# A preparation block spread over GpSimd and ScalarE, with part of the weight splitting moved into the first routing

**Profile.** The page is one execution under the profiler, slowest core; times in us unless marked ns, Lnnn a source line. Parts: engine busy times, 40 slices in busy tenths (PEclk is TensorE's granted clock), DMA queues, the critical chain, the costliest instruction groups (busy, mean ns, idle before and its releaser), DMA issues. The chain is left out here.

```text
span 1578.8 us, 43823 instructions
## 1 busy us (share of the span) xinstructions
PE 1436.3 (91%) x14442; PEld 1043.2 (66%) x14443; DVE 1207.7 (76%) x2664; ACT 980.8 (62%) x1464; POOL 459.8 (29%) x672
## 2 busy tenths in 40 slices
PE   1399999988999999999999997999999799799797
PEld 0289999974566666666666655999999544699443
DVE  7678888875788787887878863888888698587695
ACT  2266666642666666666666664666666399577597
POOL 1622122202122222222322212222112188222585
PEclk9999999996999999999999998999999899999899
DMA  5000000000000000000000000000000000000011
GB/s 235 1 2 0 0 0 0 0 1 1 2 2 2 1 0 0 0 0 0 0 0 1 2 2 2 1 0 0 0 0 0 1 1 1 1 1 0 8 47 54
DMA packets 9528, 14.41 MB, mean 9 GB/s; under 512 B 368, under 2 KB 8560, under 8 KB 8688
## 3 DMA queue, kind: packets, MB, share of 16 engines
q1 hardware_dynamic: 9456, 13.44, 2.3%
HBM read 9.25 MB, written 4.19 MB: 9 GB/s over the span
## 5 line engine op out<-in xcount | busy, mean ns | idle before, releaser
L1300 DVE TENSOR_REDUCE neg_max<-splat_fill_ps 128x2 f16<-128x512 f32 x512 | 334.0, 691 | 91.5 <-PE splat_fill_ps L1079 87.6
L1225 ACT ACTIVATE splat_probs<-splat_ring 128x1024 f32<-128x1024 f32 x256 | 248.2, 1021 | 98.0 <-PE splat_ring L1106 98.0
L864 ACT ACTIVATE zones_a_hidden<-zones_a_hidden_ps,gelu_scale 128x1024 f32<-128x1024 f32 x96 | 107.0, 1115 | 85.4 <-PE zones_a_hidden_ps L794 84.1
L864 ACT ACTIVATE zones_b_hidden<-zones_b_hidden_ps,gelu_scale 128x1024 f32<-128x1024 f32 x96 | 107.1, 1116 | 84.3 <-PE zones_b_hidden_ps L794 84.1
L1106 PE MATMUL splat_ring<-splat_queries,splat_keys 32*128 32x256 f32 x2048 | 153.0, 393 | 4.1 <-ACT splat_probs L1225 3.2
L1079 PE MATMUL splat_fill_ps<-splat_keys,splat_queries 32*128 32x256 bf16 x1024 | 146.7, 280 | 5.9 <-DVE neg_max L1300 3.1
L1120 PE MATMUL splat_mixed_ps<-splat_probs,values 128*32 128x256 f32 x2048 | 137.0, 385 | 0.4 <-ACT splat_probs L1225 0.4
L913 DVE SCALAR_TENSOR_TENSOR zones_a_hid_lo<-zones_a_hidden,unit_scale,zones_a_hid_hi 128x1024 f16<-128x1024 f32 x96 | 123.8, 1290 | 3.4
L913 DVE SCALAR_TENSOR_TENSOR zones_b_hid_lo<-zones_b_hidden,unit_scale,zones_b_hid_hi 128x1024 f16<-128x1024 f32 x96 | 123.6, 1288 | 3.4
L1106 PEld LDWEIGHTS splat_ring<-splat_queries,splat_keys 32*128 32x128 f32 x2048 | 99.9, 185 | 11.3 <-ACT splat_probs L1225 4.0
L133 POOL TENSOR_TENSOR splat_ended_shifted<-splat_ended_moments,eps 128x2 f32<-128x2 f32 x32 | 6.3, 197 | 343.9 <-DVE splat_ended_moments L127 343.9
(11 more groups left out here) (351 smaller groups left out, 3495.9 us busy)
## 6 DMA issues: line engine op xcount, KB each, us to landing
x_res<-rows SPq DMA_DIRECT2D x4, 1024.0 KB, 19.0
out<-x_res SPq DMA_DIRECT2D x16, 256.0 KB, 2.3
stage_a<-wa SPq DMA_DIRECT2D x1, 2048.0 KB, 8.8
stage_b<-wb SPq DMA_DIRECT2D x1, 2048.0 KB, 13.2
packed<-table SPq DMA_DIRECT2D x1, 840.0 KB, 4.4
```

What stands on the lines that cost most here:

```text
L864: nc.scalar.activation(hidden[k][:, :, :], hidden_ps[of][:, :, :], ACT.Gelu_apprx_tanh, scale=s.gelu_scale[:, :]).then_inc(gelu_done, 1)
L1225: nc.scalar.activation(probs[u % PROB_BUFFERS][:, :, :, :].rearrange("p h k i -> p (h k) i"), ring[u % 2][:, :, :], ACT.Exp).then_inc(exp_ ...
L1300: nc.vector.tensor_reduce(s.neg_max[:, tile, t:t + 2, GROUP * g + SPLATS], fill_ps[f % 2][:, :, :], AX.X, ALU.max, negate=True).then_inc(m ...
```

**Starting point.**

| Quantity | Value |
| --- | --- |
| Three runs | 1579.84, 1581.09, 1581.40 us, median 1581.09 |
| Profiled execution, its own time | 1580.55 us |
| Its span, first to last instruction | 1578.8 us |
| PE busy | 1436.3 us, 91% of the span |
| DVE busy | 1207.7 us, 76% |
| ACT busy | 980.8 us, 62% |
| POOL busy | 459.8 us, 29% |
| End of `start` to the first instruction of `route` | 66.2 to 66.5 us |
| End of `route` | 77.1 us |

**Computes.**

```python
x = x + 0.5 * _L0_ffn_ref(_layernorm(x), W1, b1, W2, b2, Wa, Wb)
x = x + _L0_attn_ref(_layernorm(x), splat_centers, ..., qkv_w, out_w)
x = x + 0.5 * _L0_ffn_ref(_layernorm(x), W1, b1, W2, b2, Wa, Wb)
x = x + 0.5 * _L1_ffn_ref(_layernorm(x), Win, bin_, W1, b1, W2, b2, Wout, bout)
x = x + _L1_attn_ref(_layernorm(x), W, b)
x = x + 0.5 * _L1_ffn_ref(_layernorm(x), Win, bin_, W1, b1, W2, b2, Wout, bout)
```

```python
pooled = x.mean(axis=1)
h = jnp.tanh(pooled @ W1 + b1)
probs = jax.nn.softmax(h @ W2 + b2, axis=-1)
top_p, top_i = jax.lax.top_k(probs, TOP_K)
...
z = jax.nn.gelu(x @ Wa[e]) @ Wb[e]
zone_outputs = zone_outputs + z * w[:, e, None, None]
```

**Patch.** Most of DVE's list between the Gaussian constants and the first row maximum leaves DVE. ACT takes the copies out of PSUM, the halved rows and the two biases; it also keeps `consts` in a new SBUF tile `wide`. POOL takes the spline constants and, from `wide`, the bias split and the assembly of `feature_bias`, with three new tiles `own_part`. DVE keeps the reduction `own_spline`, earlier in its list, and waits for the packed table only after it.

ACT now writes the scaled `stage_a` back in float32 and makes `wa_hi` from it in a second pass, so that `wa_lo` becomes a plain difference. A tanh on a spent column stands ahead of `sum_rows` in ACT's list. POOL makes its quarter of `wb_lo` after its fourth piece. DVE makes `wa_lo` and the other three quarters of `wb_lo` no longer in `start` but in the first `route`, at three places; `stage_a` and `stage_b` live until then. The second `route` has none of it. PE waits for one more semaphore, `knots_ready`, ahead of the `kept_bias` products.

```diff
--- before.py
+++ after.py
@@ -387,9 +387,12 @@
...
+        wide = sb("splatw_wide", [P, 2, P], F32)
+        own_part = [sb(f"splatw_own_part{i}", [P, 2, P], BF16) for i in range(BIAS_PARTS)]
...
@@ -427,13 +430,37 @@
...
-                pool.wait_ge(blank, 1)
+                pool.wait_ge(packed_loaded, 16)
+                pool.wait_ge(own_ready, 1)
+                pool_link = Chain(pool, pool_links)
+                for half in range(2):
+                    pool_link(nc.gpsimd.tensor_scalar(scaled[:, half, :], s.relu_scale[:, half, :],
+                                                      s.spline_bin[:, half:half + 1], None, ALU.mult))
+                pool_link(nc.gpsimd.tensor_tensor(s.relu_bias[:, :, :], scaled[:, :, :], s.knot_b1[:, :, :], ALU.add))
+                nc.gpsimd.tensor_scalar_mul(s.minus_bias[:, :, :], s.relu_bias[:, :, :], -1.0)
+                for half in range(2):
+                    for knot in range(CHUNK_KNOTS):
+                        last = nc.gpsimd.tensor_scalar(s.knot_sum[:, half, knot, :], s.own_spline[:, :],
+                                                       s.knot_w2[:, half, knot:knot + 1], None, ALU.mult)
+                last.then_inc(knots_ready, 1)
+
+                pool.wait_ge(consts_kept, 1)
+                pool_link(nc.gpsimd.tensor_copy(part[0][:, :, :], wide[:, :, :]))
+                pool_link(nc.gpsimd.tensor_tensor(rest[0][:, :, :], wide[:, :, :], part[0][:, :, :], ALU.subtract))
+                pool_link(nc.gpsimd.tensor_copy(part[1][:, :, :], rest[0][:, :, :]))
+                pool_link(nc.gpsimd.tensor_tensor(rest[1][:, :, :], rest[0][:, :, :], part[1][:, :, :], ALU.subtract))
+                pool_link(nc.gpsimd.tensor_copy(part[2][:, :, :], rest[1][:, :, :]))
+                for n in range(BIAS_PARTS):
+                    pool_link(nc.gpsimd.tensor_scalar(own_part[n][:, :, :], part[n][:, :, :], bias_row[:, n:n + 1],
+                                                      None, ALU.mult))
+                pool_link(nc.gpsimd.tensor_tensor(own_part[0][:, :, :], own_part[0][:, :, :], own_part[1][:, :, :],
+                                                  ALU.add))
+                nc.gpsimd.tensor_tensor(s.feature_bias[:, :, :], own_part[0][:, :, :], own_part[2][:, :, :], ALU.add)
                 for n in range(PIECES):
                     moments.power(pool, n)
-                    if n == 0:
-                        pool.wait_ge(high_ready, 1)
-                        nc.gpsimd.tensor_tensor(s.wb_lo[:, 0:LOW_SPLIT], s.stage_b[:, 0:LOW_SPLIT],
-                                                s.wb_hi[:, 0:LOW_SPLIT], ALU.subtract)
+                pool.wait_ge(high_ready, 1)
+                nc.gpsimd.tensor_tensor(s.wb_lo[:, 0:LOW_SPLIT], s.stage_b[:, 0:LOW_SPLIT], s.wb_hi[:, 0:LOW_SPLIT],
+                                        ALU.subtract)
 
...
@@ -449,6 +476,7 @@
                 pe.wait_ge(rows_ready, 1)
+                pe.wait_ge(knots_ready, 1)
...
@@ -479,20 +507,37 @@
...
                 nc.scalar.activation(log_temp[:, :], temp[:, :], ACT.Ln).then_inc(act_done, 1)
+                nc.scalar.activation(half_row[:, :], s.bout_row[:, :], ACT.Copy, scale=0.5).then_inc(rows_ready, 1)
+                nc.scalar.activation(s.wout4[:, :], s.wout4[:, :], ACT.Copy, scale=0.5)
+                nc.scalar.activation(s.attn1_bq[:, :], s.attn1_bqk[:, 0:1], ACT.Copy, scale=1.0 / math.sqrt(P))
+                act.wait_ge(transposed, 1)
+                nc.scalar.activation(s.wqk[:, :, :].rearrange("d k c -> d (k c)"), turned[:, 0:2 * P], ACT.Copy)
+                nc.scalar.activation(s.wv[:, :], turned[:, 2 * P:3 * P], ACT.Copy)
+                nc.scalar.activation(s.wo[:, :], turned[:, 3 * P:4 * P], ACT.Copy)
+                act.wait_ge(consts_ready, 1)
+                nc.scalar.activation(wide[:, :, :], consts[:, :, :], ACT.Copy).then_inc(consts_kept, 1)
+                act.wait_ge(bias_ready, 1)
+                for t in range(PAIR):
+                    nc.scalar.activation(s.half_bias[:, t, :], out_bias[:, :], ACT.Copy)
+
+                nc.scalar.activation(s.spline_b2[:, :], kept_bias[:, :], ACT.Identity, bias=s.spline_b2[:, :])
                 act.wait_ge(scale_ready, 1)
                 nc.scalar.activation(s.stage_b[:, :], s.stage_b[:, :], ACT.Copy,
                                      scale=scale[:, 1:2]).then_inc(scaled_ready, 1)
                 act.wait_ge(scaled_ready, 1)
                 nc.scalar.activation(s.wb_hi[:, :], s.stage_b[:, :], ACT.Copy).then_inc(high_ready, 1)
-                nc.scalar.activation(s.wa_hi[:, :], s.stage_a[:, :], ACT.Copy,
-                                     scale=scale[:, 0:1]).then_inc(high_ready, 1)
+                nc.scalar.activation(s.stage_a[:, :], s.stage_a[:, :], ACT.Copy,
+                                     scale=scale[:, 0:1]).then_inc(scaled_ready, 1)
+                act.wait_ge(scaled_ready, 2)
+                nc.scalar.activation(s.wa_hi[:, :], s.stage_a[:, :], ACT.Copy)
+
+                nc.scalar.activation(sig[:, :], sig[:, :], ACT.Tanh)
                 act.wait_ge(sums_done, 1)
                 nc.scalar.activation(s.sum_rows[:, :], sums_ps[:, :], ACT.Copy)
...
@@ -500,10 +545,7 @@
...
-                dve.wait_ge(packed_loaded, 16)
                 dve.wait_ge(masks_ready, 1)
-                nc.vector.tensor_scalar(temp[:, :], s.temperature[:, :], 0.1, 10.0,
-                                        ALU.max, ALU.min).then_inc(temp_ready, 1)
...
@@ -523,7 +565,11 @@
...
                 splat_link(nc.vector.tensor_copy(same_tile[:, :].rearrange("p (t r) -> p t r", t=FTILES),
                                            in_tile[:, :].unsqueeze(2).to_broadcast([P, FTILES, GROUP])))
-
+                nc.vector.tensor_reduce(s.own_spline[:, :], s.ident32[:, :].rearrange("p (j m) -> p m j", j=CHUNK_KNOTS),
+                                        AX.X, ALU.add).then_inc(own_ready, 1)
+                dve.wait_ge(packed_loaded, 16)
+                nc.vector.tensor_scalar(temp[:, :], s.temperature[:, :], 0.1, 10.0,
+                                        ALU.max, ALU.min).then_inc(temp_ready, 1)
                 dve.wait_ge(act_done, 2)
                 splat_link(nc.vector.tensor_scalar(c[:, :], s.deltas[:, :], sig[:, :], 0.2, ALU.mult, ALU.mult))
...
@@ -553,43 +599,6 @@
...
                 last.then_inc(wide_ready, 1)
-                dve.wait_ge(transposed, 1)
-                nc.vector.tensor_copy(s.wqk[:, :, :], turned[:, 0:2 * P].rearrange("d (k c) -> d k c", k=2))
-                nc.vector.tensor_copy(s.wv[:, :], turned[:, 2 * P:3 * P])
-                nc.vector.tensor_copy(s.wo[:, :], turned[:, 3 * P:4 * P])
-
-                dve.wait_ge(consts_ready, 1)
-                splat_link(nc.vector.tensor_copy(part[0][:, :, :], consts[:, :, :]))
-                splat_link(nc.vector.tensor_tensor(rest[0][:, :, :], consts[:, :, :], part[0][:, :, :], ALU.subtract))
-                splat_link(nc.vector.tensor_copy(part[1][:, :, :], rest[0][:, :, :]))
-                splat_link(nc.vector.tensor_tensor(rest[1][:, :, :], rest[0][:, :, :], part[1][:, :, :], ALU.subtract))
-                splat_link(nc.vector.tensor_copy(part[2][:, :, :], rest[1][:, :, :]))
-                splat_link(nc.vector.tensor_scalar(s.feature_bias[:, :, :], part[0][:, :, :], bias_row[:, 0:1], None,
-                                             ALU.mult))
...
-                spline_link(nc.vector.tensor_reduce(s.own_spline[:, :],
-                                             s.ident32[:, :].rearrange("p (j m) -> p m j", j=CHUNK_KNOTS),
-                                             AX.X, ALU.add))
...
-                spline_link(nc.vector.tensor_scalar_mul(s.wout4[:, :], s.wout4[:, :], 0.5))
-                nc.vector.tensor_scalar_mul(half_row[:, :], s.bout_row[:, :], 0.5).then_inc(rows_ready, 1)
-                nc.vector.tensor_scalar_mul(s.attn1_bq[:, :], s.attn1_bqk[:, 0:1], 1.0 / math.sqrt(P))
-                dve.wait_ge(bias_ready, 1)
-                for t in range(PAIR):
...
-                    nc.vector.tensor_copy(s.half_bias[:, t, :], out_bias[:, :])
...
-                nc.vector.tensor_tensor(s.spline_b2[:, :], kept_bias[:, :], s.spline_b2[:, :], ALU.add)
...
@@ -616,14 +625,9 @@
...
                     moments.statistics(dve, n)
-                dve.wait_ge(high_ready, 2)
-                nc.vector.scalar_tensor_tensor(s.wa_lo[:, :], s.stage_a[:, :], scale[:, 0:1], s.wa_hi[:, :],
-                                               ALU.mult, ALU.subtract)
-                nc.vector.tensor_tensor(s.wb_lo[:, LOW_SPLIT:], s.stage_b[:, LOW_SPLIT:], s.wb_hi[:, LOW_SPLIT:],
-                                        ALU.subtract)
-def route(nc, s, stage):
+def route(nc, s, stage, halves=False):
...
@@ -693,11 +697,16 @@
...
                 nc.vector.scalar_tensor_tensor(s.shift[:, :], s.mean[:, :], -1.0, s.rstd[:, :],
```

(12 more changed lines are left out.)

21 lines of the change are left out of this document (4 added, 17 removed).

**Outcome.** New time over old: 0.9894, so faster.

| Quantity | Before | After |
| --- | --- | --- |
| Median of the runs | 1581.21 us (1579.84 to 1581.40, 4 runs) | 1563.66 us (1563.14 to 1563.83, 4 runs) |
| Ratio, 95% interval | | 0.9894, 0.9881 to 0.9906 |
| Profiled execution, its own time | 1580.55 us | 1563.83 us |
| Its span | 1578.8 us | 1562.0 us |
| `shift` starts | 66.48 us | 49.72 us |

The kernel became 17.5 us faster by the medians. The two spans differ by 16.8 us, in three places: 16.76 us are won up to `shift`, 1.32 us are given back between `shift` and the first product, and 1.36 us come after it.

What follows compares the result with a forecast made beforehand. DVE's list ahead of the maxima and two long subtractions holding POOL were taken to bound the first 85 us. 1580.55 - 16.15 + 1.55 = 1565.95, plus 0.54 to the median, gives 1566.5 us; range 1561.5 to 1570.5.

Steps and rivals of the forecast that it cites:

- the early CAST: Rival at POOL's first fills: DVE's waiting CAST gets in between two fills, constants end 2.4 us earlier, 1564.1 us; chance 0.22.
- Part 1: DVE's list ahead of the row maxima: work leaves DVE, maxima start at 14.6 instead of 23.07, 8.5 us earlier.
- Part 2: Work ACT and POOL take over in the block: hidden, ACT with 7 us to spare, POOL's wide instructions with 2.7.
- Part 3: End of the block: without long subtractions holding POOL, its last piece and `shift` come 16.15 us earlier, 7.65 from the hold.
- Part 4: First routing: the subtractions moved there cost 1.55 us together.
- The rival of dear instructions: POOL's new instructions in the block cost more: wide ones up to +6.6 us, small ones +1.75; 1568 to 1575 us; chance 0.15.
- the slower one: Rival: POOL's chain in the block ends after 47.7, delaying the powers of all four pieces; about 1586 us; chance 0.02.
- the first term: First routing, `wa_lo` behind `shift`: the 4096-column subtraction ends after the logits are ready, costing 0.9 us.
- the second: First routing, next 1024 columns: 1.12 us of subtraction where DVE had little idle time, costing 0.65 us.
- the third: First routing, 2048 columns: 2.24 us within DVE's 2.42 us wait for PE, no cost, 0.2 us to spare.
- The rival of a clock that moves: Granted clock at stage changes behind 85 us falls or rises at another time: 2 us either way, 1564.5 to 1568.5; chance 0.06.
- a sign of being wrong: From the routing's end to the span's end: a distance changing by more than 2 us would show the forecast wrong.

Runs made afterwards that it cites:

- experiment 9: Changed kernel, but POOL waits for the end of each of its first three fills before issuing the next; 1561.98 us, 0.9878 of before.
- experiment 1: Changed kernel, but DVE makes `wa_lo` and three quarters of `wb_lo` at the end of the preparation block again; 1567.36 us, 0.9917 of before.
- experiment 3: Kernel before, with the two long subtractions cut into seven touching pieces of 1024 columns; 1580.22 us, 0.9996 of before.
- experiment 2: Changed kernel, but with the preparation back on DVE and the subtractions still in the routing; 1572.70 us, 0.9950 of before.
- experiment 8: Changed kernel without the early tanh that loads the table in the block; 1563.58 us, 0.9891 of before.
- experiment 11: Changed kernel with three fills behind the scales, the subtractions in other gaps, and no early tanh; 1559.82 us, 0.9871 of before.
- experiment 6: Changed kernel with DVE's subtractions in other gaps of the routing and of `zones`; 1561.57 us, 0.9878 of before.
- experiment 7: Changed kernel with three fills behind `feature_bias` and the subtractions in other gaps; 1561.79 us, 0.9879 of before.
- experiment 10: Changed kernel with three fills waiting for the scales, beside the statistics, and the subtractions in other gaps; 1558.93 us, 0.9861 of before.
- experiment 4: Kernel before, subtractions cut into seven pieces of 1024 columns, DVE waiting for each piece's end before issuing the next; 1575.76 us, 0.9971 of before.
- experiment 12: Changed kernel with only three fills moved behind a wait for the scales, beside the statistics; 1561.66 us, 0.9883 of before.
- experiment 5: Changed kernel with three of POOL's four fills moved behind `feature_bias`; 1563.04 us, 0.9889 of before.

**Why the prediction was right.**

The forecast was 1566.5 us and the result is 1563.66, inside the range, 2.84 us off. The time alone does not speak for the forecast's mechanism: it lies below the 1564.9 to 1568.5 us that the forecast gave itself, and nearer to the 1564.1 us of the early CAST. What tells them apart is the trace, with the maxima at 13.94 (14.6 forecast, 12.2 with an early CAST). Step by step, by the profiled executions; the last five rows add up to the sum, and the first three are parts of the fourth:

| Step | Forecast | Measured | Difference |
| --- | --- | --- | --- |
| Part 1: maxima start at | 14.6 | 13.94 | -0.66 |
| Part 2: POOL's wide chain ends | 28.5 | 23.18 | hidden either way |
| Part 2: POOL's last piece | 47.7 | 46.95 | -0.75 |
| Part 3: `shift`, against before | -16.15 | -16.76 | -0.61 |
| Part 4: routing up to the first product | +1.55 | +1.32 | -0.23 |
| After the first product | 0 | -1.36 | -1.36 |
| What lies around the span | 0 | +0.08 | +0.08 |
| From the profiled execution to the median | +0.54 | -0.17 | -0.71 |
| Sum of the last five | | | -2.83 |

*Part 1* held by its mechanism: the CAST stayed out until the fills were over, and the early-CAST rival fell in this kernel. Experiment 9 shows that it was near: with a linked seam DVE gets in at once. The two sizes in it were a little high. `c` came at 9.15, not 9.35, and DVE's constants take 4.87 us from `c`, where they took 4.50, which is 0.37 us for POOL's small instructions, not 0.75. The rows that grew are those beside POOL's eight `knot_sum`. POOL's small instructions are dearer than the copies that priced them, 4.2 us for twelve from 9.38 to 13.5, near 0.35 us each; nothing waits for that.

*Part 2*: ACT's passes and the table load end at 41.74 (40.46 + 1.28), 19.1 us after the maxima, as worked out. POOL's ten wide instructions took 7.4 us, not 12.2: casts 0.40, two-input ones 0.67, those with a column operand 0.93 us, and links between them. The rival of dear instructions fell, and the slower one with it.

*Part 3*: the size of the hold was right (7.65 forecast; `shift` moved by 16.76 and the maxima by 9.13, so 7.63) and its picture half right. That the waiting engine doesn't get in between two instructions of the other is no rule; experiments 1 and 3 show POOL getting in at some touching seams. What the subtractions cost hardly depends on it, as POOL is held until both are through in either case. The move of the quarter of `wb_lo` cost nothing: it ends at 49.02, 0.27 us ahead of the end of `sum_rows`. From POOL's last piece to `shift` it is 2.77 us and not 2.63; the 0.14 us are not the quarter's, since experiment 2 has it in the same place and needs 2.63 (56.05 to 58.68).

*Part 4*: the first term (forecast 0.9) is 0.72, the second (0.65) is 0.60, the third is nothing, as stated. Experiment 1 gives the gross cost of the subtractions, 2.2 us, and experiments 8 and 11 that of the table.

*The rival of a clock that moves* is in the last rows: -1.36 us after the first product, in a part of the program that has the same instructions in all kernels here, but for subtractions of 1024 columns in experiments 6, 7, 10 and 11. Over the fourteen profiles this rest lies between 1495.0 and 1498.7 us. The three longest are those of before and of experiments 3 and 4, the kernels made from it, so a relation to the change isn't ruled out. The last stage shows where it comes from: over its first 20 us the granted clock is 0.67 or 0.68 before and in experiments 3 and 12, and 0.80 to 0.83 after and in the ten other experiments. From there to the end before is the slowest, experiment 3 within 0.1 us of it, experiment 12 0.8 us faster, and after 1.6. Why the clock comes back sooner was not tested and stays open. This is the largest single difference to the forecast, below the 2 us that the forecast named as a sign of being wrong, and no row of before could have given its sign.

The Trainium skill, "SBUF — State Buffer", section "Who interferes with whom", has VectorE and GpSimd share ports, with the other blocked for the whole instruction, and two-input VectorE operations in the way only of GpSimd's that read. The holds agree with it: POOL's copy and addition behind the subtractions, DVE's two-column instructions behind a fill. In one place they don't: in experiment 4 POOL's power ran for 2.9 us beside DVE's subtractions, which kept their length. What the page says per instruction did not decide who is served at a seam; here that came out both ways.

**What to carry to other kernels.**

Here DVE's two long instructions cost time not by their own length but by a short one of POOL that stood behind them. Look for a copy of 0.2 us that takes 4 or 7, and move either side into a stretch in which the other does work that it doesn't collide with. Where they can't be moved, cut the long one and make it wait for itself between the pieces (5.0 us in experiment 4); pieces that only touch let the other in at some seams and not at others, and gave nothing in experiment 3. When a move brings a gain in one place, look at what now stands beside the moved work (experiment 5: 2.4 us won at the CAST and lost at a two-column instruction) before calling the move useless.

**What the runs showed of the hardware.**

- *Seams.* A POOL instruction that waited behind DVE's two-input subtractions got in at 4 of 8 touching seams (before 0 of 1, experiment 1 1 of 1, experiment 3 3 of 6), and a DVE instruction behind POOL's fills at 0 of 14 (three each in after and experiments 1, 6 and 8, where the CAST took 4.41 or 4.42 us; one each in 5 and 7). At seams where the issuing engine waited for its own end, the other got in 5 times of 5 (4 in experiment 4, 1 in experiment 9). The link costs about 0.1 us a piece.
- *What a fill on POOL holds.* A CAST of 3 columns (4.41 us for 0.81 or less), a TENSOR_SCALAR of 1x2 (2.42 us for 0.16) and one of 16 columns (0.99 for 0.23) were held. The reduction of 1x256 (0.41 us at 21.46 in experiment 5), the statistics (3.19 us at 23.72 in experiment 10, both as after) and TENSOR_SCALARs of a single column (0.10 to 0.15 us at 2.79 to 3.11 in experiment 5, under the fill at 2.28) were not.
- *POOL's power.* 2.9 us on 128x16; beside it DVE's subtractions kept their length (1.28 and 1.22 us for 1024 columns, experiments 3 and 4), though it could not start behind them.
- *POOL's instruction kinds.* In the preparation, on 128x256, the one with a column operand took 0.93 us (bfloat16), the two-input one 0.67 (bfloat16 or float32), the cast from float32 to bfloat16 0.40. There an operand in a column cost more than a second array.
